# Longer rows for the first loads, the next unit's scores taken ahead of the softmax's end, and Wo's differences on GpSimd

## The diff under test

Three things. The inputs of the embedding are laid out in DRAM as the loads read them: weights and the first two tiles' patches of a chunk in one row ("first", four loads of one, one, two and two chunks of 256 KB each), the patches of each later slot in one row for each partition, and the two bias tables in one. In every pass, DVE takes the scores of units 2 and 3 ahead of finishing units 1 and 2; the subtraction of the maximum stays where it was. The differences of layer 0's Wo are made by GpSimd, behind its bias addition in pass 0, and no longer by DVE. TensorE's order isn't changed.

```diff
--- before.py
+++ after.py
@@ -51,6 +51,7 @@
 NEG_MASK = -100000.0
 FAR = -3.0e38
 INT8_MAX = 127.0
+FIRST = [slice(0, 1), slice(1, 2), slice(2, 4), slice(4, 6)]
 HI, LO = 0, 1
 
 PARTS = ((HI, HI), (HI, LO), (LO, HI))
@@ -134,10 +135,10 @@
 
 
         early = sb("early", [P, KD * 3 * HDIM + PAIRS * D])
-        patches = early[:, 0:KF * TOKENS].rearrange("p (k n) -> p k n", k=KF)
-        tok_w = early[:, KF * TOKENS:KF * (TOKENS + D)].rearrange("p (k n) -> p k n", k=KF)
-        tok_bias = sb("tok_bias", [P, D])
-        pos = sb("pos", [P, D])
+        first = early[:, 0:KF * (D + 2 * P)].rearrange("p (k n) -> p k n", k=KF)
+        patches = early[:, KF * (D + 2 * P):KF * (D + TOKENS)].rearrange("p (s k n) -> p s k n", k=KF, n=2 * P)
+        biases = sb("biases", [P, 2, D])
+        tok_bias, pos = biases[:, 0, :], biases[:, 1, :]
         wqkv = sb("wqkv", [P, 2, KD, 3 * HDIM], F32R)
         wo0 = sb("wo0", [P, PAIRS, D])
         bqkv = [sb(f"bqkv{l}", [P, 3 * PAIRS]) for l in range(2)]
@@ -271,25 +272,16 @@
             return [(f"wqkv{layer}_{p}", raw[layer][:, cols[p]], t[f"wqkv{layer}"][:, cols[p]])
                     for p in pieces]
 
+        def first_chunks():
+
+            return [(f"first{c}", first[:, ks, :], t["first"][:, ks, :]) for c, ks in enumerate(FIRST)]
+
         def tiles(s):
-
-            cols = slice(s * 2 * P, (s + 1) * 2 * P)
-            return [(f"patches{s}", patches[:, :, cols], t["patches"][:, :, cols])]
-
-        def first_chunks():
-
-            return [load for k in range(KF) for load in (
-                (f"tok_w{k}", tok_w[:, k, :], t["tok_w"][:, k, :]),
-                (f"patches0_{k}", patches[:, k, 0:2 * P], t["patches"][:, k, 0:2 * P]))]
-
-        def second_chunks():
-
-            return [(f"patches1_{g}", patches[:, 2 * g:2 * g + 2, 2 * P:4 * P],
-                     t["patches"][:, 2 * g:2 * g + 2, 2 * P:4 * P]) for g in range(KF // 2)]
+            return [(f"patches{s}", patches[:, s - 1, :, :], t["patches"][:, s - 1, :, :])]
 
         loads = [
-            *first_chunks(), *second_chunks(),
-            ("tok_bias", tok_bias[:, :], t["tok_bias"]), ("pos", pos[:, :], t["pos"]), *tiles(2), *tiles(3),
+            *first_chunks(), *tiles(1),
+            ("biases", biases[:, :, :], t["biases"]), *tiles(2), *tiles(3),
             *weights(0, INIT_ORDER[0]), ("bqkv0", bqkv[0][:, :], t["bqkv0"]),
             ("keep", keep[:, :], t["keep"]), ("masked", masked[:, :], t["masked"]),
             ("w1", raw_w1, t["w1"]), ("wo0", raw_wo[0], t["wo0"]), ("w2", w2[:, :, :], t["w2"]),
@@ -336,9 +328,8 @@
 
             pool.memset(pt[:, 0, :, :], 0.0).then_inc(consts, 1)
             pool.memset(pt[:, 1, :, :], 0.0).then_inc(consts, 1)
-            pool.wait_ge(loaded["tok_bias"], 16)
-            pool.wait_ge(loaded["pos"], 16)
-            pool.tensor_tensor(tok_bias[:, :], tok_bias[:, :], pos[:, :], ALU.add).then_inc(tokb_ready, 1)
+            pool.wait_ge(loaded["biases"], 16)
+            pool.tensor_tensor(tok_bias, tok_bias, pos, ALU.add).then_inc(tokb_ready, 1)
             pool.wait_ge(consts, 4)
 
             def power(k, half, first=0, last=HT):
@@ -393,6 +384,12 @@
                     ins.then_inc(h_biased, 1)
 
                 add_bias()
+                if p == 0:
+                    for part in range(2):
+                        pairs = slice(part * PAIRS // 2, (part + 1) * PAIRS // 2)
+                        pool.wait_ge(wo_hi_ready, part + 1)
+                        pool.tensor_tensor(wo_lo[0][:, pairs, :], raw_wo[0][:, pairs, :],
+                                           wo0_hi[part][:, :, :].bitcast(F32), ALU.subtract).then_inc(wo_lo_ready, 1)
                 split_o(0)
                 split_o(1)
                 split_o(2)
@@ -609,30 +606,34 @@
                                            start=(k == 0), stop=(k == KD - 1))
                     mm.then_inc(dve_full, 1)
 
+            def patch(k, i):
+                if i < 2:
+                    return first[:, k, D + i * P:D + (i + 1) * P]
+                return patches[:, i // 2 - 1, k, i % 2 * P:(i % 2 + 1) * P]
+
             def embed(s):
 
                 slot = d_use(("embed", s))
+                if s > 0:
+                    pe.wait_ge(loaded[f"patches{s}"], 16)
                 if s < 2:
                     for k in range(KF):
                         if s == 0:
-                            pe.wait_ge(loaded[f"tok_w{k}"], 16)
-                            pe.wait_ge(loaded[f"patches0_{k}"], 16)
-                        elif k % 2 == 0:
-                            pe.wait_ge(loaded[f"patches1_{k // 2}"], 16)
+                            for c, ks in enumerate(FIRST):
+                                if ks.start == k:
+                                    pe.wait_ge(loaded[f"first{c}"], 16)
                         for e in range(2):
-                            i = 2 * s + e
-                            mm = pe.matmul(slot[:, e, 0:D], patches[:, k, i * P:(i + 1) * P],
-                                           tok_w[:, k, :], start=(k == 0), stop=(k == KF - 1))
+                            mm = pe.matmul(slot[:, e, 0:D], patch(k, 2 * s + e), first[:, k, 0:D],
+                                           start=(k == 0), stop=(k == KF - 1))
                     mm.then_inc(dve_full, 1)
                     return
-                pe.wait_ge(loaded[f"patches{s}"], 16)
                 for e in range(2):
                     i = 2 * s + e
                     if i == TILES - 1:
                         pe.wait_ge(consts, 1)
                         turn("first", 1)
                     for k in range(KF):
-                        mm = pe.matmul(slot[:, e, 0:D], patches[:, k, i * P:(i + 1) * P], tok_w[:, k, :],
+                        mm = pe.matmul(slot[:, e, 0:D], patch(k, i), first[:, k, 0:D],
                                        start=(k == 0), stop=(k == KF - 1))
                 mm.then_inc(dve_full, 1)
 
@@ -1039,7 +1040,7 @@
                 dve.wait_ge(dve_full, half * D_OUT + s + 1)
                 for e in range(2):
                     ins = dve.tensor_tensor(h[:, half * HT + 2 * s + e, :], dslot[s][:, e, 0:D],
-                                            tok_bias[:, :], ALU.add)
+                                            tok_bias, ALU.add)
                     if e == 0:
                         step(ins)
                 ins.then_inc(dve_emptied, 1)
@@ -1055,12 +1056,6 @@
                 dve.tensor_tensor(w1[:, LO, :, :].rearrange("p k n -> p (k n)"), raw_w1,
                                   w1[:, HI, :, :].rearrange("p k n -> p (k n)").bitcast(F32),
                                   ALU.subtract).then_inc(w1_lo, 1)
-
-            def split_wo0(part):
-                pairs = slice(part * PAIRS // 2, (part + 1) * PAIRS // 2)
-                dve.wait_ge(wo_hi_ready, part + 1)
-                dve.tensor_tensor(wo_lo[0][:, pairs, :], raw_wo[0][:, pairs, :],
-                                  wo0_hi[part][:, :, :].bitcast(F32), ALU.subtract).then_inc(wo_lo_ready, 1)
 
             def split_wo1():
                 dve.wait_ge(wo_hi_ready, 3)
@@ -1103,10 +1098,9 @@
             def attention(p, norm=None):
                 layer, half = p // HALVES, p % HALVES
 
-                def softmax_shift(q):
+                def take(q):
 
                     n = D_AT[p, "s", q]
-                    s = S[:, q % 2, :, :]
                     dve.wait_ge(dve_full, n + 1)
                     for g in range(GROUPS):
                         rows = slice(g * WIN, (g + 1) * WIN)
@@ -1124,7 +1118,11 @@
                         if g < GROUPS - 1:
                             step(ins)
                     ins.then_inc(dve_emptied, 1)
-                    dve.wait_ge(dve_emptied, n + 1)
+
+                def softmax_shift(q):
+
+                    s = S[:, q % 2, :, :]
+                    dve.wait_ge(dve_emptied, D_AT[p, "s", q] + 1)
                     if layer == 0:
                         settle()
                         m = masked[:, :].rearrange("p (u k) -> p u k", u=1).broadcast_to([P, UNIT, WIN])
@@ -1157,17 +1155,17 @@
                         last = dve.transpose(pt[rows, q % 2, :, near], S[rows, q % 2, :, :])
                     last.then_inc(pt_ready, 1)
 
+                take(0)
                 softmax_shift(0)
                 if p < PASSES - 1:
                     normalise(norm, 1 - half)
                 softmax_finish(0)
+                take(1)
                 softmax_shift(1)
-                if p == 0:
-                    split_wo0(0)
+                take(2)
                 softmax_finish(1)
                 softmax_shift(2)
-                if p == 0:
-                    split_wo0(1)
+                take(3)
                 softmax_finish(2)
                 softmax_shift(3)
                 softmax_finish(3)
@@ -1266,11 +1264,11 @@
         return b.reshape(-1, P).T
 
     img = x["x"].reshape(IMAGES, 3, 4, 16, 4, 16)
```

(8 more changed lines are left out.)

## The computation

```python
h = patches(x) @ W.T + b + pos_emb                      # 768 features a patch
h = h + attention0(layernorm(h))   # causal softmax(q k / 8), 16 tokens an image, then Wo + bias
h = h + ffn0(layernorm(h))         # relu up to 1024, 8-bit float rounding, down, rounded
h = h + attention1(layernorm(h))   # the same with an ALiBi term
h = h + int8_product(layernorm(h)) # both sides quantised to int8, 256 x 256
```

## Where the time went without the edit

| what | before |
|---|---|
| time, median of 3 | 315.71 us |
| the profiled execution's own time | 315.15 us |
| its span in the profile | 313.4 us |
| TensorE busy | 288.8 us (92%) |
| DVE busy | 229.0 us (73%) |
| ACT busy | 156.8 us (50%) |
| GpSimd busy | 90.3 us (29%) |
| DVE idle before the row sum (L1142), for ACT's exponential | 17.0 us in 16 |
| DMA in the first 10 us / the next 10 us | 207 / 329 GB/s |
| TensorE busy, 0 to 20 us | 17.97 us |
| TensorE busy, 94 to 130 us (most of pass 1) | 36.00 us |
| TensorE busy, 292 to 313.4 us | 7.26 us |

### Profiler output for the unedited kernel

The page is one execution under the profiler, slowest core; times in us unless marked ns, Lnnn a source line. Parts: engine busy times, 40 slices in busy tenths (PEclk is TensorE's granted clock), DMA queues, the critical chain, the costliest instruction groups (busy, mean ns, idle before and its releaser), DMA issues.

```text
span 313.4 us, 7807 instructions
## 1 busy us (share of the span) xinstructions
PE 288.8 (92%) x3364; PEld 239.6 (76%) x3364; DVE 229.0 (73%) x456; ACT 156.8 (50%) x270; POOL 90.3 (29%) x99
## 2 busy tenths in 40 slices
PE   8999999998999999999998999999999999988522
PEld 7778778888888788979886777788988778777401
DVE  0069699998449978952687998697807669789495
ACT  1037784773724376563868334568462446724300
POOL 3010510324515020633340450034353103303463
PEclk9999999999999999999999999999999999997955
DMA  6999400000000000400930000000000000000003
GB/s 189 291 391 411 150 3 2 2 3 0 4 0 2 2 2 3 135 4 0 311 127 0 1 2 3 0 2 2 2 2 2 2 0 2 2 3 2 0 0 134
DMA packets 9265, 17.19 MB, mean 55 GB/s; under 512 B 1424, under 2 KB 6928, under 8 KB 8720
## 3 DMA queue, kind: packets, MB, share of 16 engines
q1 hardware_dynamic: 9232, 16.71, 15.2%
HBM read 15.66 MB, written 1.05 MB: 53 GB/s over the span
## 4 chain that ended last, share of the span: by engine, by line
PE 58%; DVE 26%; ACT 4%; DMA 3%; issue 3%; SPq 3%; POOL 1%; DVEq 0%; ACTq 0%
PE banks L475 38%; DVE pt L1157 6%; DVE work L1123 5%; PE banks L533 4%; PE dslot L515 4%; PE dslot L553 4%; PE dslot L554 3%; DMA work<-wqkv_dram 3%; PE dslot L562 3%; SPq L315 3%; DVE work L1147 2%; DVE wqkv L1013 2%; DVE rowsum L1142 1%; POOL xt L356 1%; DVE work L1131 1%
## 5 line engine op out<-in xcount | busy, mean ns | idle before, releaser
L475 PE MATMUL banks<-xt,wqkv 128*128 128x512 f32 x384 | 93.2, 396 | 0.7 <-POOL xt L356 0.6
L475 PEld LDWEIGHTS banks<-xt,wqkv 128*128 128x128 f32 x384 | 71.5, 188 | 18.5 <-POOL xt L356 0.9
L475 PE MATMUL banks<-wqkv,xt 128*128 128x512 f32 x192 | 51.5, 404 | 0.0
L1157 DVE STREAM_TRANSPOSE pt<-work 32x512 f32<-32x512 f32 x64 | 45.0, 703 | 1.2
L385 POOL TENSOR_TENSOR ot_lo<-ot_full,ot_hi 128x512 fp32r<-128x512 f32 x16 | 20.3, 1287 | 74.1 <-ACT ot_hi L801 74.1
L475 PEld LDWEIGHTS banks<-wqkv,xt 128*128 128x128 f32 x192 | 34.8, 188 | 8.1
L385 POOL TENSOR_TENSOR ot_lo<-early,ot_hi 128x512 fp32r<-128x512 f32 x16 | 20.2, 1286 | 65.8 <-ACT ot_hi L801 65.8
L554 PE MATMUL dslot<-wo_lo,ot_hi 128*128 128x256 f32 x128 | 31.9, 285 | 0.0
L784 ACT ACTIVATE work<-banks 128x512 f32<-128x512 f32 x24 | 14.2, 597 | 29.0 <-PE banks L475 26.5
L1183 DVE TENSOR_TENSOR h<-dslot,h 128x256 f32<-128x256 f32 x16 | 6.0, 415 | 29.7 <-PE dslot L562 29.7
L348 POOL TENSOR_TENSOR rstd<-veps,mhalf 128x4 f32<-128x4 f32 (+1 forms) x9 | 9.5, 1056 | 53.5 <-DVE veps L954 53.5
(11 more groups left out here) (118 smaller groups left out, 511.1 us busy)
## 6 DMA issues: line engine op xcount, KB each, us to landing
work<-wqkv_dram SPq DMA_DIRECT2D x6, 512.0 KB, 10.3
early<-wqkv_dram SPq DMA_DIRECT2D x6, 512.0 KB, 5.7
ot<-w_dram SPq DMA_DIRECT2D x2, 1024.0 KB, 13.4
early<-patches_dram SPq DMA_DIRECT2D x2, 768.0 KB, 8.6
wo<-wo_dram SPq DMA_DIRECT2D x1, 1024.0 KB, 13.5
early<-wo_dram SPq DMA_DIRECT2D x1, 1024.0 KB, 9.2
out_dram<-ot SPq DMA_DIRECT2D x4, 256.0 KB, 2.2
early<-tok_w_dram SPq DMA_DIRECT2D x6, 128.0 KB, 2.8
```

Of the source, the lines that this page charges most:

```text
L475: mm = pe.matmul(out, lhsT(a, k), rhs(b, k), start=((k, a, b) == terms[0]), stop=((k, a, b) == terms[-1]))
L1157: last = dve.transpose(pt[rows, q % 2, :, near], S[rows, q % 2, :, :])
```

## On the chip

New time over old: 1.0376, so slower.

The changed kernel took 327.04 us, the median of 4 runs (325.95 to 329.87), against 315.66 us before (314.86 to 316.18): the ratio is 1.0376, with a 95% interval of 1.0308 to 1.0445. It is slower by some 3.8%. The profiled execution took 327.24 us, its span is 325.5 us, 12.1 us over that of before.

The account below looks back on a forecast made before the run. TensorE, busy 92% of the span, was taken to set the time. From 315.7 us, 2.2 came off at the start and 1.6, 1.0, 1.3 and 0.6 were added for passes 1, 0, 2 and 3: 318.0 us, range 314.2 to 319.8.

Parts of the forecast that it names:

- the mechanism in the passes: Attention passes: DVE stands 3.6 us for unit 2's scores in pass 1, finishes unit 1 afterwards, and comes out 2.2 us later.
- The order's terms: Passes 1, 2 and 3: DVE's earlier takes were to cost 1.6, 1.3 and 0.6 us.
- slack for the missing mask: Pass 2: no mask to add and somewhat more slack, so a loss of 1.3 us.
- relief for DVE: Pass 0: Wo's differences, 1.14 us twice, leave DVE; waits for scores of 2.3 and about 1.1 us leave 1.0 us net loss.
- The start: First two embedding slots: longer rows and fewer loads bring instructions from 0.26 towards 0.22 us and save 2.2 us.
- The other side named: Before attend 3: TensorE itself late, unit 3's transposes have more slack, 312.5 us; faster by over 0.5% had chance 0.17.

## Afterwards

### Why the prediction was wrong

318.0 us was forecast, in a range of 314.2 to 319.8, and 327.04 us measured. The direction was right, and the mechanism in the passes too; the sizes were not, and one cost was missed entirely.

**The main cause: DVE's new order.** With it alone the kernel took 325.9 us, a ratio of 1.0327 (1.0286 to 1.0369), where the whole change gave 1.0376; in span it is 9.2 of the 12.1 us. DVE works its list in order, so it stands before each take until TensorE has made those scores: 23.5 us in all in the changed kernel and 19.8 us with the order alone, against 1.7 us before, for 10 us less waiting on ACT. What counts is unit 3, the last of a pass. Before, DVE finished unit 2 while the scores of unit 3 weren't there yet, and had 13.1 us of span from these scores to unit 3's end. Now it waits for them first and finishes unit 2 after, which makes 15.6 us (both in pass 1), and TensorE stands 2.3 us ahead of its last attend in three passes. With the take of unit 3 alone moved ahead, passes 1 and 2 grew by 2.25 and 2.14 us, nearly as much as with both takes moved (2.45 and 2.33). That kernel took 330.1 us, ratio 1.0469 (1.0426 to 1.0513), over the 325.9 with both; its traced execution shows 2.1 us of the difference, and the rest is open.

**The order's terms were too small.** The prediction had this mechanism, with a wait of 3.6 us in pass 1 (3.65 measured) and DVE 2.2 us behind after it (unit 2 was shifted 31.1 us after the pass's first scores instead of 28.9), but took 1.6, 1.3 and 0.6 us for passes 1, 2 and 3. They measured 2.45, 2.34 and 2.45 us. For pass 1 it took 0.6 us off the 2.2 us of delay with no row behind it; there was no slack, and one operation beside GpSimd added 0.6 us (1.27 instead of 0.69) where before another had cost 0.36. In pass 2 it gave slack for the missing mask: there is some, but the scores of unit 3, and not DVE's work, set when DVE goes on. In pass 3 quantising starts 2.2 us later after scores 0 than it did (46.4 against 44.15 us), and TensorE begins to transpose the quantised tokens 2.1 us later (53.05 against 50.9 us). First the kernel before, then the changed one:

```profile
289.34 0.69 DVE L995 TENSOR_SCALAR w2q<-xn 128x1024 bf16<-128x1024 f32 x1
...
290.10 0.40 PE L468 MATMUL banks<-identb,w2q 128*128 128x128 bf16 x4 [0.26 <-DVE w2q L995]
```

```profile
300.20 1.64 DVE L996 TENSOR_SCALAR w2q<-xn 128x1024 bf16<-128x1024 f32 x1
...
301.89 1.03 PE L465 MATMUL banks<-identb,w2q 128*128 128x128 bf16 x8 [2.65 <-DVE w2q L996]
```

TensorE's wait of 2.65 us shows no loss by itself: with DVE's order as before and Wo's differences made late on GpSimd it was 2.69 us too, and pass 3 with the tail took 74.21 us as before. What counts is the 2.1 us by which the tokens are late. Of the steps of quantising, the last one lost 0.95 us beside GpSimd's differences (1.64 instead of 0.69 us), and the first one, which had lost as much before, took 1.0 us less.

**Wo's differences were counted as work taken away.** This is the step that failed most. Pass 0 was forecast at a net loss of 1.0 us, with the 2.3 us of Wo's work put down as relief for DVE and nothing for GpSimd's work beside it. It cost 4.9 us: 1.8 us with the new order alone, 2.5 us with Wo's differences on GpSimd alone, and 0.6 us more with both. GpSimd's two subtractions, from 40.4 to 45.6 us, held up two DVE operations with both inputs in SBUF, 0.69 to 2.05 us for the longer. Through ACT this reached TensorE's scores 1 1.5 us later, and behind the wait of 2.31 us the granted clock was 0.50 for 3 us, which cost another 1.5 us. With this part alone the kernel took 317.5 us, ratio 1.0065 (1.0044 to 1.0085). With GpSimd starting 10 us later wait and clock were as before, and 316.6 us were left, ratio 1.0030 (1.0019 to 1.0042): even then DVE gained nothing, since another operation was held (the mask's addition of unit 1, 2.47 instead of 0.69 us) and two waits for ACT of 0.70 us, which Wo's work had filled, came back. The Trainium skill, "SBUF — State Buffer", section "Who interferes with whom", says that a DVE instruction with two SBUF inputs contends with a GpSimd instruction that reads SBUF, and that the one that comes second waits. By that rule, the trace agrees: the mask and the subtraction lengthened, while the take from PSUM (0.69 us an operation) and the maximum (0.69 us) beside the same GpSimd work did not.

**The start gave nothing.** 2.2 us were forecast from longer rows and fewer loads, and 0.06 us came; the new layout alone gave a ratio of 1.0001 (0.9988 to 1.0013). The data rate of the first 12 us did rise, from 208 to 296 GB/s. But the 0.26 us an instruction that were to become 0.22 were a mean: the last 28 of the 48 instructions took 0.22 us each before, and only the first 20 went at the pace of their loads. What wasn't seen is that two chunks now come in one load of 512 KB whose end TensorE awaits: it landed 6.24 us after issue, and TensorE waited 2.10 us. The wait of 0.59 us ahead of the third slot went, but the first two slots ended some 0.6 us later, and the third slot began at 16.67 us, where it had begun at 16.64. By the bytes moved until then, 0.8 MB were of loads issued behind it, which points to the queue working on several at once. This is argued from the rates; holding the later loads back, or loading those chunks one by one, wasn't tried.

**The other side named,** 312.5 us because TensorE itself is late for attend 3, didn't come: TensorE was there, and waited 2.3 us each time.

The parts add up as follows: in span, 9.2 us for the order alone and 2.8 for Wo alone make 12.0, and the whole change is 12.1. By the ratios, 1.0327, 1.0065 and 1.0001 multiply to 1.0395, inside the interval of the whole change. The executions of the kernels with the new order spread over 2.6 to 4.7 us, those without it over at most 2.0. With the take of unit 3 alone moved, the longer ones had a lower mean granted clock; with the order alone, two of 324.44 and 327.02 us had nearly the same (0.962 and 0.963). Why they spread so is open.

### What to carry to other kernels

Work taken ahead of a wait helps only if its own input is there by then. Before moving it in an in-order engine, compare two times in the trace: when the engine comes to the place, and when the producer is done; in pass 1 these were 111.1 and 114.7 us for unit 2, and 122.2 and 125.3 us for unit 3, whose take made nearly all of the loss. The engine had used most of these gaps for other work. A wait that shows in the profile (17 us for ACT) may be slack on an engine whose real limit is the next input. And an engine that takes over another's work has to be looked at for what runs beside it, operation by operation, not only for its own idle time.

### What the runs showed of the hardware that was not expected

- A two-input GpSimd subtraction on SBUF held DVE's two-input SBUF operations until it ended: 0.69 us became 2.05 us in the changed kernel, 2.47 us with Wo's differences made later, 1.57 us beside the differences of the attention output. Operations with one tensor from SBUF and scalars were held too: the last step of quantising took 1.64 instead of 0.69 us. DVE operations with an input in PSUM and reductions kept their time.
- Granted clock: behind waits of TensorE of 2.31, 2.35 and 2.94 us it was at 0.50 for about 3 us. Behind three other waits of 2.3 us in the changed kernel it stayed at 1.00 in passes 0 to 2, and with the take of unit 3 alone moved, a wait of 2.94 us in pass 0 was followed by the fall and one of 2.94 us in pass 1 was not. So the length of the wait alone doesn't say whether the clock falls. The Trainium skill, "TensorE: Matmul & The Clock Gate", section "What's actually happening", has 1.2 GHz as the level of an idle engine and 2.4 GHz as that of a busy one; the rows agree with these two levels.
- A load of 512 KB in rows of 4 KB took 6.24 us to land with loads issued ahead of it and behind it, while the whole queue moved 250 to 380 GB/s.
